# Attention and mixture-of-experts layer on eight cores: the first head pair projected once and spread by DMA

## The diff under test

- Pair 0 is projected once for both heads, as the other pairs are, into `q_nat` and `k_nat`, and spread by DMA: six projections become three, and its DMAs (twelve, since the low part of its keys goes in halves) go ahead of those of pair 1 on the sync queue, but for the low part of the second half of its keys, which goes behind pair 1 (`s_k1`).
- `q_nat` and `k_nat` have two buffers each; a pair waits for the spreading of the pair two before it.
- x is loaded first and alone: the first weights and the bias columns move from ScalarE's queue to the sync queue, behind x.
- The normalised tokens are signalled tile by tile; each transpose waits for its own tile.
- The row maxima of the first head (4 tiles) are computed from rows 0 to 63 of `q_nat` and `k_nat`, high parts alone, instead of from the stacks (128 rows: high and low part of q against the high part of k twice).
- The high part of the remaining weights is made by GpSimd instead of ScalarE; the low part of pair 0's weights by VectorE instead of GpSimd.
- The order of the first projections, maxima and low parts on the engines follows from this; at g = 0 the scores no longer come ahead of the projection.

```diff
-FIRST = [(0, "k0h0"), (0, "qh0"), (0, "k1h0"), (1, "k0"), (1, "k1"), (1, "q"),
-         (0, "v0"), (0, "k0h1"), (0, "qh1"), (0, "k1h1"), (0, "v1")]
-FIRST_BANK = [2, 3, 6, 7, 2, 3, 7, 6, 2, 3, 6]
+FIRST = [(0, "k0"), (0, "q"), (0, "k1"), (1, "k0"), (1, "k1"), (1, "q"), (0, "v0"), (0, "v1")]
+FIRST_BANK = [2, 3, 6, 7, 2, 3, 2, 6]
...
-BY_POOL = [what for what in FIRST if what[0] == 1 or what[1][0] == "v"]
+BY_POOL = FIRST[3:]
...
-FIRST_MAX = 6
+FIRST_MAX, NATURAL_MAX = 6, 4
...
-    return g < 2
+    return g == 1
...
-        q_nat, k_nat = sb("q_nat", [P, 2, QUERIES], F16), sb("k_nat", [P, 2, KEYS], F16)
+        q_nat, k_nat = sb("q_nat", [P, 2, 2, QUERIES], F16), sb("k_nat", [P, 2, 2, KEYS], F16)
...
+            sp.dma_start(stage[:, 0:2, 0:P], dram["w_first"][:, 0:2, 0:P]).then_inc(s_w0, 16)
+            sp.dma_start(cols[:], dram["cols"]).then_inc(s_cols, 16)
...
+            def place_first_low(c, placed):
+
+                o = slice(c * 512, (c + 1) * 512)
+                sp.wait_ge(*low_done((0, f"k{c}")))
+                for h in range(2):
+                    sp.dma_start(k_one[0:HEAD, 0, h, o], k_nat[h * HEAD:(h + 1) * HEAD, 0, 1, o]).then_inc(placed, 16)
...
-            first_q_max(0)
+            place_q(0)
+            place_k(0)
             place_k(1)
             place_q(1)
-            first_q_max(1)
+            place_first_low(1, s_k1)
...
             for i in range(2):
-                pe.wait_ge(s_xn[i], 1)
                 for t in range(QT):
+                    pe.wait_ge(s_xn, QT * i + t + 1)
                     ins = pe.transpose(psum[:, i, t * P:(t + 1) * P], xn[:, QT * i + t, :], ident[:])
...
-                if pair > 0:
+                b = pair % STACKS
+                if m < NATURAL_MAX:
+                    pe.wait_ge(s_phi, PROJ_AT[0, "k1"] + 1)
+                    q, k = q_nat[0:HEAD, 0, 0, :], k_nat[0:HEAD, 0, 0, :]
+                else:
                     pe.wait_ge(*stacks_placed(pair))
...
+                if pair == 0 and keys[0] == 4 and h == 0:
+                    pe.wait_ge(s_k1, 32)
...
-            for i in range(5):
+            for i in range(3):
                 first_projection(i)
             max_tile(0)
             max_tile(1)
+            first_projection(3)
+            first_projection(4)
+            max_tile(2)
             first_projection(5)
+            max_tile(3)
             first_projection(6)
...
-                    act.wait_ge(*stacks_placed(pair - 1))
+                    act.wait_ge(*stacks_placed(pair - 2))
...
+            def weights_high(n):
+                pool.wait_ge(s_w1[n], 16)
+                nc.gpsimd.tensor_copy(w_hi[:, n, WF:HK], stage[:, n, WF:HK]).then_inc(s_whp, 1)
...
+                if (pair, piece) == (2, "k1"):
+                    dve.wait_ge(s_k1, 32)
+                elif pair >= 2:
+                    dve.wait_ge(*(stacks_placed if piece == "q" else second_stacks_placed)(pair - 2))
...
+            dve.wait_ge(s_w0h, 1)
+            nc.vector.tensor_tensor(w_lo[:, 0:2, 0:P], stage[:, 0:2, 0:P], w_hi[:, 0:2, 0:P],
+                                    ALU.subtract).then_inc(s_w0l, 1)
...
-            for i in range(3):
+            for i in range(2):
                 projection_low(FIRST[i])
             for m in range(4):
                 reduce_tile(m)
-            for i in range(7, 10):
-                projection_low(FIRST[i])
+            projection_low(FIRST[2])
             for m in range(4, FIRST_MAX):
                 reduce_tile(m)
```

More of the change, by code:

```diff
@@ L102 @@
 PROJ = list(FIRST)
-USES = [("proj",) + FIRST[6], ("rows", 0, 0)]
+USES = [("proj",) + FIRST[3], ("rows", 0, 0)]
 for _g in range(TOTAL + LAG):
@@ L220, in build_program @@
         w_hi, w_lo = sb("w_hi", [P, 3, HK], F16), sb("w_lo", [P, 3, HK], F16)
-        w0_hi, w0_lo = sb("w0_hi", [P, 2, 2, 2, HEAD], F16), sb("w0_lo", [P, 2, 2, 2, HEAD], F16)
         late_hi, late_lo = sb("late_hi", [P, LATE, HK], F16), sb("late_lo", [P, LATE, HK], F16)
@@ L266, in build_program @@
         s_var, s_rstd = sem("ln1_variance"), sem("ln1_rstd")
-        s_xn = [sem(f"ln1_done{i}") for i in range(2)]
+        s_xn = sem("ln1_tile_done")
         s_xT, s_xTh, s_xTl = sem("xT_in_psum"), sem("xT_hi_ready"), sem("xT_lo_ready")
         s_w0h, s_w0l = sem("w0_hi_ready"), sem("w0_lo_ready")
-        s_wh, s_wl = sem("w_hi_ready"), sem("w_lo_ready")
+        s_wh, s_whp, s_wl = sem("w_hi_ready"), sem("w_hi_by_gpsimd"), sem("w_lo_ready")
         s_lwh, s_lwl = sem("late_hi_ready"), sem("late_lo_ready")
@@ L275, in build_program @@
         s_c32, s_plp = sem("projection_float32"), sem("projection_lo_by_gpsimd")
-        s_qm = [sem(f"first_q_max_placed{h}") for h in range(2)]
+        s_k1 = sem("pair0_second_keys_low_placed")
         s_kq = [sem(f"stacks_placed{b}") for b in range(STACKS)]
@@ L332, in placed_before @@
         def placed_before(pair):
-            return pair // STACKS + (1 if pair % STACKS else 0)
+            return pair // STACKS + 1
         def stacks_placed(pair):
@@ L392, in place_k @@
                     r = slice(h * HEAD, (h + 1) * HEAD)
-                    sp.dma_start(k_stack[0:HEAD, b, h, :], k_nat[r, 0, :]).then_inc(s_kq[b], 16)
-                    sp.dma_start(k_stack[HEAD:P, b, h, :], k_nat[r, 0, :]).then_inc(s_kq[b], 16)
+                    sp.dma_start(k_stack[0:HEAD, b, h, :], k_nat[r, pair % 2, 0, :]).then_inc(s_kq[b], 16)
+                    sp.dma_start(k_stack[HEAD:P, b, h, :], k_nat[r, pair % 2, 0, :]).then_inc(s_kq[b], 16)
+                if pair == 0:
+                    place_first_low(0, s_lo1[0])
+                    return
                 sp.wait_ge(*low_done((pair, "k1")))
                 for h in range(2):
-                    sp.dma_start(k_one[0:HEAD, b, h, :], k_nat[h * HEAD:(h + 1) * HEAD, 1, :]).then_inc(s_lo1[b], 16)
+                    sp.dma_start(k_one[0:HEAD, b, h, :],
+                                 k_nat[h * HEAD:(h + 1) * HEAD, pair % 2, 1, :]).then_inc(s_lo1[b], 16)
             def place_q(pair):
@@ L402, in place_q @@
                 for h in range(2):
-                    high = q_nat[h * HEAD:(h + 1) * HEAD, 0, :].unsqueeze(1).to_broadcast([HEAD, 2, QUERIES])
+                    high = q_nat[h * HEAD:(h + 1) * HEAD, pair % 2, 0, :].unsqueeze(1).to_broadcast([HEAD, 2, QUERIES])
                     sp.dma_start(q_both[0:HEAD, b, h, :, :], high).then_inc(s_kq[b], 16)
@@ L406, in place_q @@
                 for h in range(2):
[L407 to L412, removed]
-            first_q_max(0)
+                    sp.dma_start(q_stack[HEAD:P, b, h, :],
+                                 q_nat[h * HEAD:(h + 1) * HEAD, pair % 2, 1, :]).then_inc(s_kq[b], 16)
+            place_q(0)
+            place_k(0)
             place_k(1)
             place_q(1)
-            first_q_max(1)
+            place_first_low(1, s_k1)
             for g in range(TOTAL):
@@ L428, in sync_program @@
                 if g == 3:
-                    sp.wait_ge(s_wl, 6)
+                    sp.wait_ge(s_wl, 5)
                     for i in range(1, SLOTS_STAGE):
@@ L449, in project @@
             wh, wl = w_hi[:, n, hp], w_lo[:, n, hp]
-            if "h" in piece:
-                h = int(piece[-1])
-                wh, wl = (w[:, n, h, :, :].rearrange("p a k -> p (a k)") for w in (w0_hi, w0_lo))
             if piece[0] == "v":
@@ L462, in project @@
                 pe.matmul(psum[:, bank, :], wh, xT_hi[:, c], start=True, stop=False)
-                if "h" in piece and piece[-1] == "0":
-                    pe.wait_ge(s_w0l, n + 1)
+                if what == (0, "k0"):
+                    pe.wait_ge(s_w0l, 1)
                 pe.matmul(psum[:, bank, :], wl, xT_hi[:, c], start=False, stop=False)
-                if what in ((0, "k0h0"), (0, "k1h0")):
+                if what in ((0, "k0"), (0, "k1")):
                     pe.wait_ge(s_xTl, 1 + int(piece[1]))
@@ L488, in max_tile @@
                 pair, h, t = m // 8, m // 4 % 2, m % 4
-                if pair > 0:
+                b = pair % STACKS
[3 more added lines that the diff above has]
+                else:
                     pe.wait_ge(*stacks_placed(pair))
-                else:
-                    pe.wait_ge(*low_done((0, f"qh{h}")))
-                    pe.wait_ge(s_phi, PROJ_AT[0, f"k1h{h}"] + 1)
+                    q, k = q_stack[:, b, h, :], k_stack[:, b, h, :]
                 if UNIT_BEFORE["max", m]:
                     pe.wait_ge(*unit_free(("max", m)))
-                b = pair % STACKS
                 for i in range(2):
-                    ins = pe.matmul(unit_banks(("max", m))[:, i, :], q_stack[:, b, h, t * P:(t + 1) * P],
-                                    k_stack[:, b, h, i * 512:(i + 1) * 512], start=True, stop=True)
+                    ins = pe.matmul(unit_banks(("max", m))[:, i, :], q[:, t * P:(t + 1) * P],
+                                    k[:, i * 512:(i + 1) * 512], start=True, stop=True)
                 ins.then_inc(s_mx, 1)
```

(89 more changed lines are left out.)

24 lines of the change are left out of this document (3 added, 21 removed).

## The computation

```python
def _L0_attn_ref(x, Wq, bq, Wk, bk, Wv, bv, Wo, bo, gamma, beta):   # x: 4 x 1024 x 128
    q = jnp.einsum('bsd,dhk->bshk', x, Wq) + bq                     # 16 heads of 64
    k = jnp.einsum('bsd,dhk->bshk', x, Wk) + bk
    v = jnp.einsum('bsd,dhk->bshk', x, Wv) + bv
    scores = jnp.einsum('bqhk,bshk->bhqs', q, k) * scale
    attn = jax.nn.softmax(scores, axis=-1)
    ctx = jnp.einsum('bhqs,bshk->bqhk', attn, v)
    attn_out = jnp.einsum('bqhk,hkd->bqd', ctx, Wo) + bo
    y = x + attn_out
    return layernorm(y) * gamma + beta
...
x = x + _L0_attn_ref(_layernorm(x), Wq, bq, Wk, bk, Wv, bv, Wo, bo, gamma, beta)
x = x + _L0_ffn_ref(_layernorm(x), W1, b1, W2, b2, Wr, br)          # 8 experts, the best 2 weighted
```

## Where the time went without the edit

| | |
|---|---|
| time, median of 3 runs | 247.64 us (245.64 to 247.93) |
| time of the profiled execution | 248.26 us |
| its span on the slowest core (core 4) | 246.7 us |
| spans of the 8 cores | 241.9 to 246.7 us |
| mean granted clock of the cores | 0.986 to 1.000 |
| busy share of the span: PE / DVE / ACT / POOL | 94% / 72% / 62% / 69% |
| chain that ended last: PE / DVE / issue / ACT / sync queue / DMA | 79% / 5% / 4% / 3% / 3% / 3% |
| `k_stack<-k_nat`, `k_one<-k_nat`, `q_both<-q_nat`: median from issue to landing | 2.4 / 2.4 / 2.0 to 2.5 us |
| exponentials of steps 0, 1, 2, 3, 4 start at | 29.49, 31.46, 34.94, 37.68, 40.50 us |

### One profiled run, no edit

How to read it: one execution, slowest core, us unless ns; L and a number is a source line. 1 busy time by engine, 2 the same in 40 slices (tenths; PEclk the granted TensorE clock), 3 DMA queues, 4 the chain that set the end, 5 groups by cost and what they waited for, 6 DMA issues and landing times.

```text
span 246.7 us, 8490 instructions; the slowest of 8 cores (241.9 to 246.7 us)
## 1 busy us (share of the span) xinstructions
PE 231.8 (94%) x3065; PEld 170.4 (69%) x3065; DVE 176.6 (72%) x316; ACT 151.8 (62%) x231; POOL 170.2 (69%) x137
## 2 busy tenths in 40 slices
PE   6499969999999999999999999999999899889995
PEld 6454526656666665675676566788999688779994
DVE  1848785868988878978888789873737668563433
ACT  2249766558576676765857747576644566567671
POOL 5726597979949687496774968896334647665562
PEclk9959999999999999999999999999999999999999
DMA  5912647606403803720610440000000000000000
GB/s 127 277 60 55 157 98 210 237 3 148 131 0 75 209 4 102 167 96 5 156 40 3 99 97 3 3 0 3 3 4 3 4 1 3 3 1 25 3 3 21
DMA packets 10263, 16.26 MB, mean 66 GB/s; under 512 B 1896, under 2 KB 5744, under 8 KB 10224
## 3 DMA queue, kind: packets, MB, share of 16 engines
q1 hardware_dynamic: 9680, 15.55, 23.8%
q10 hardware_dynamic: 544, 0.18, 0.3%
HBM read 7.06 MB, written 0.26 MB: 30 GB/s over the span
## 4 chain that ended last, share of the span: by engine, by line
PE 79%; DVE 5%; issue 4%; ACT 3%; SPq 3%; DMA 3%; POOL 1%; ACTq 0%; DVEq 0%; POOLq 0%
PE psum L538 11%; PE psum L534 10%; PE psum L498 10%; PE psum L575 6%; PE psum L577 6%; PE psum L573 6%; PE psum L742 3%; PE psum L744 3%; PE psum L743 3%; PE psum L718 3%; PE psum L722 3%; PE psum L719 2%; PE psum L462 2%; PE psum L468 2%; PE psum L465 2%
## 5 line engine op out<-in xcount | busy, mean ns | idle before, releaser
L1018 POOL TENSOR_TENSOR probs_lo<-probs 128x1024 f16<-128x1024 f32 x49 | 98.1, 2010 | 37.6 <-ACT probs L882 36.6
L1110 DVE TENSOR_REDUCE mcol<-psum 128x1 f32<-128x1024 f32 x64 | 77.1, 1219 | 13.4 <-PE psum L498 12.8
L882 ACT ACTIVATE probs<-psum 128x1024 f32<-128x1024 f32 x64 | 65.5, 1024 | 30.2 <-PE psum L534 27.7
L573 PE MATMUL psum<-v_ext,probs 128*128 128x65 f16 x512 | 53.7, 193 | 0.0
L575 PE MATMUL psum<-v_ext,probs 128*128 128x64 f16 x512 | 53.7, 195 | 0.0
L577 PE MATMUL psum<-v_ext,probs_lo 128*128 128x65 f16 x512 | 53.5, 191 | 0.0
L573 PEld LDWEIGHTS psum<-v_ext,probs 128*128 128x128 bf16 x512 | 47.8, 97 | 5.8 <-issue 0.3
L575 PEld LDWEIGHTS psum<-v_ext,probs 128*128 128x128 bf16 x512 | 47.7, 97 | 5.4
L577 PEld LDWEIGHTS psum<-v_ext,probs_lo 128*128 128x128 f16 x512 | 47.6, 99 | 0.0
L1033 POOL TENSOR_TENSOR h_lo<-h 128x256 f16<-128x256 f32 x48 | 29.7, 625 | 14.8 <-ACT h L916 13.8
L916 ACT ACTIVATE h<-psum,cols_sb 128x256 f32<-128x256 f32 x64 | 29.9, 474 | 15.4 <-PE psum L722 13.7
(11 more groups left out here) (117 smaller groups left out, 434.3 us busy)
## 6 DMA issues: line engine op xcount, KB each, us to landing
stage<-late SPq DMA_DIRECT2D x9, 512.0 KB, 5.3
k_stack<-k_nat SPq DMA_DIRECT2D x28, 128.0 KB, 2.4
k_one<-k_nat SPq DMA_DIRECT2D x14, 128.0 KB, 2.4
q_both<-q_nat SPq DMA_DIRECT2D x14, 128.0 KB, 2.5
stage<-w_rest SPq DMA_DIRECT2D x3, 384.0 KB, 8.0
q_both<-q_nat SPq DMA_DIRECT2D x14, 64.0 KB, 2.0
xb<-x SPq DMA_DIRECT2D x2, 256.0 KB, 4.8
stage<-w_first SPq DMA_DIRECT2D x2, 128.0 KB, 5.9
```

The source lines that it names most:

```text
L573: pe.matmul(o, ph, v[:, 0:HEAD + 1], start=(kt == 0 and t == 0), stop=False, skip_group_check=True)
L882: nc.scalar.activation(probs[:, g % RING, :], unit_banks(("scores", g)).rearrange("p a b -> p (a b)"), ACT.Exp, scale=SCALE).then_inc(s_ex ...
L1018: nc.gpsimd.tensor_tensor(probs_lo[:, g % RING, :], p, high_half(p), ALU.subtract).then_inc(s_lop, 1)
L1110: nc.vector.reduce_max(mcol[:, pair % 2, h, t:t + 1], unit_banks(("max", m)), AX.XY).then_inc(s_red, 1)
```

## A guess before measuring

TensorE's own work was taken to bound the kernel from 36 us on, with the start-up and then the sync queue setting when steps begin. 247.64 - 2.5 = 245.1 us, between 243.0 and 247.6 us.

## On the chip

Change in run time: +0.56%.

The changed kernel took 248.22 us (median of 20 runs, 247.41 to 248.92) against 246.9 us for the kernel before, run beside it. The ratio is 1.0056, with a 95% interval of 1.0041 to 1.0071: slower by about 0.6%, by more than its uncertainty. Some executions fell in a slower state, in which the cores of a whole die show a lower clock (264 to 283 us, three of the 20 of the kernel before and none of the changed one), and every ratio here compares only the others. The profiled run took 248.22 us; its cores span 245.1 to 246.6 us at a mean clock of 0.986 to 0.993. Before, five of the eight cores had a clock of 1.000.

What follows compares the result with a forecast made beforehand.

Steps and rivals of the forecast that it cites:

- The sum: Whole kernel: 247.64 us before, less the 2.5 us gained at step 2, gives 245.1 us.
- TensorE bounds everything from 36 us on, so what the start-up gains reaches the end: Later steps: TensorE busy 15.64 of 16 us from 36 us on, so start-up gains should reach the end unchanged.
- the second buffers of `q_nat` and `k_nat` buy nothing: From 36 us on: nothing on TensorE waits for buffers, so second buffers of the natural order gain nothing.
- The first reduction starts near 18.1 us instead of 20.19 us: Start-up: x alone, transposes under the normalisation and fewer projections ahead bring the first reduction from 20.19 to near 18.1 us.
- its pieces, 0.4, 0.7 and 0.9 us: Start-up: x loaded alone 0.4 us, second four transposes under the normalisation 0.7, first maximum behind three projections, not five, 0.9.
- Step 0 gains 2.1 us: After four reductions of 4.62 us in a row, the row DMA goes out near 23.7 us, not 25.77: about 2.1 us.
- GpSimd's added copying: GpSimd: some 3 us more copying, about as much as it was idle before its first low part of a step.
- loading x alone: Start-up: x shares its 4.37 us load with nothing, an estimated gain of about 0.4 us.
- 22 issues at 0.59 us end near 29 us and the last lands near 31 us: Sync queue: twelve DMAs of pair 0 and ten of pair 1, from about 16 us on, end near 29 us.
- Step 2 then starts 2.5 us earlier, and those 2.5 us are kept: Step 2 needs the last DMA; its exponential starts near 32.4 us, not 34.94: 2.5 us gained, all kept.
- The way to the other side: Sync queue of 22 runs late, step 2 waits until 37 us, kernel takes 250 us; slower by over 1%: chance 0.08.

## Review

### Why the prediction was wrong

A time of 245.1 us was forecast, 2.5 us faster than before; measured was 248.22 us against 246.9 us, slower by 0.6%. The main cause: with the change TensorE stands idle 1.93 to 4.05 us (by core) ahead of step 2 on two DMAs that are last of 22 in one queue, and every core then runs at half clock for some microseconds. With that wait filled by 13 matmuls whose result is thrown away, and nothing else altered, no core lost its clock and the kernel took 245.42 us. Its ratio to the kernel before is 0.9964 (0.9932 to 0.9997), where the changed kernel has 1.0056: half clock cost 0.9%, some 2.3 us (2.8 us between the medians, which come from different sets of runs). The sum started from 247.64 us, the median of three runs; over 20 runs that kernel takes 246.9 us.

- *TensorE bounds everything from 36 us on, so what the start-up gains reaches the end.* Right, as to the end: in the profiled runs of the kernel before, the changed one and six variants, the time was 207.3 to 207.9 us more than the start of step 4 on the latest core. That the second buffers of `q_nat` and `k_nat` buy nothing was not tested.
- *The first reduction starts near 18.1 us instead of 20.19 us.* It started at 14.93 us on that core, but that core was a poor model. It had half clock before (0.60 from 12 to 20 us) and has it no longer there, and the five cores that kept full clock in the kernel before began their first reduction 3.0 to 3.9 us ahead of it, at 16.3 to 17.2 us. After, those five begin it at 14.3 to 15.6 us, and all eight at 14.2 to 15.6 us. On the median core the gain is 2.0 us (16.95 to 14.94 us), close to the forecast's 2.1 us (its pieces, 0.4, 0.7 and 0.9 us, add up to 2.0 us). But it priced the early matmuls at 0.43 us each, half clock, as if every core paid it. Which part of the change took the early half clock away stays open.
- *Step 0 gains 2.1 us.* On the slowest core 4.0 us (29.49 to 25.50 us), on the median core 0.9 us (26.24 to 25.35 us), less than half of what was gained at the first reduction. The forecast gave no time to the spreading of pair 0 itself: on all eight cores TensorE now waits 0.80 to 1.61 us for pair 0's stacks before the maxima of the second head, a wait that the kernel before does not have. On three cores it then waits 0.62 to 0.75 us more for GpSimd's low part of the weights, where the forecast held GpSimd's added copying to cost nothing. Of the pieces, only loading x alone (0.4 us) was tried by itself, in the old kernel. The first reduction of the median core at full clock stayed where it was (16.7 us), and the time was not measurably changed (ratio 0.9981, interval 0.9949 to 1.0014).
- *22 issues at 0.59 us end near 29 us and the last lands near 31 us.* The end was right for a wrong reason. The queue began at 13.53 us, 2.5 us earlier than reckoned, and still ended at 29.28 us: 15.75 us for 22 issues, 0.72 us each, with waits for data and one issue of 1.93 us among them. The last landed at about 32.2 us. The low keys themselves were ready at 20.47 us and issued at 28.09 us: 7.6 us of standing in line. (All on core 4.)
- *Step 2 then starts 2.5 us earlier, and those 2.5 us are kept.* This is the step that failed. Step 2 started 0.44 us earlier on core 4 (34.50 against 34.94 us) and later on all five cores that had kept full clock (on core 0 at 32.85 instead of 31.43 us). The forecast saw that step 2 needed this DMA at 31 us, but not that TensorE, ready for it by 28.4 us on that core, would stand idle, nor what comes after an idle stretch. From step 0 to step 4 the median core took 15.0 us instead of 10.3 us. With the clock held up by idle matmuls it took 12.3 us: 2.7 us of the loss is half clock, and the 2.0 us that are left stand beside a wait that was still there. The time moved by 2.3 to 2.8 us with the clock.
- *The way to the other side: the queue of 22 runs late, step 2 waits for it until 37 us, 250 us.* The mechanism came true in kind. The wait ended at 32 us, not 37 us; it was the clock, which this way did not have, that turned a gain into a loss.
- *Rivals.* That only the order of the queue was wrong: with the two late DMAs put ahead of pair 1's ten the time fell to 245.96 us (ratio 0.9971), but a wait of up to 2.8 us stood at pair 1's first maximum, so the number of issues counts as well. With pair 1's maxima moved a step later the time was 245.03 us (ratio 0.9952), and a wait of 2.0 us on VectorE's order came to the front. That any other queue would do: from ScalarE's queue the same two DMAs held up the projection of v, and the kernel took 247.79 us. That half clock comes at that time whatever TensorE does: with the wait filled it did not come on any core, with 22 matmuls (246.2 us) as with 13. The second buffers of `q_nat` and `k_nat`, the casts moved to GpSimd, the signals tile by tile and the first head's maxima from the natural order were not undone by themselves; what they are worth stays open.

The trace agrees in kind with the Trainium skill, "TensorE: Matmul & The Clock Gate", section "HAM oscillation — how this bites in real kernels": when TensorE waits on a DMA between bursts of matmuls, the next burst runs at the lower clock, and the remedy is a loop order that keeps TensorE from waiting. The waits of the page's example are about 3 to 5 us. Here the clock was 1.00 up to a wait of 1.93 to 4.05 us, and at its lowest behind it 0.50 to 0.71 in a window of 4 us; filling the wait kept 1.00 on all cores. On one core the clock fell behind a wait of only 1.93 us, shorter than those of the page.

### What to carry to other kernels

Price a wait of the engine that bounds the kernel twice: its own length, and what the clock costs behind it; here a wait of some 3 us cost the steps behind it 2.7 us of half clock on the median core, beside some 2.0 us that stayed when the clock was held. When work is moved from an engine to DMAs of one in-order queue, list each issue with the time at which its result is needed, and put the early needs first; 0.6 us an issue is small, 22 of them with what they waited for took 15.75 us. Before a forecast is built on the slowest core's trace, compare the other cores: that core may owe its place to something that the change does not touch, and the time follows whichever core is latest next.

### What the hardware showed that was not expected

Whether a core loses its clock at a given wait is not the same on all cores of one run, and the length of the wait alone does not tell. With 2.0 us of TensorE idle at the same instruction on all eight cores, five fell to half clock and three did not (two late DMAs put ahead of pair 1's, and pair 1's maxima a step later). With the DMAs put ahead alone, four cores fell after waits of 2.4 to 2.7 us, and two kept 1.00 through 2.7 and 2.8 us. With those DMAs on ScalarE's queue, two cores fell behind a wait of 1.65 us that all eight had. In the changed kernel all eight fell, one after 1.93 us, the others after 2.95 to 4.05 us. And 13 matmuls that compute nothing, 3.06 us of work, made that kernel 2.3 us faster by the ratios (2.8 us between the medians).
